# Sum over eight experts moved from TensorE to VectorE, and a new order of the whole program

## The chip, the cores and the metric

The program runs on all 8 cores of one Trainium2 chip. Each core handles one batch element (256 tokens of 128 features) and no core talks to another. The time is the device time of the slowest core in microseconds (us), the median over runs of one program. Each core has TensorE (PE), VectorE (DVE), ScalarE (ACT), GpSimd (POOL) and SyncE (SP), which here only starts DMAs; each engine takes its own instructions in a fixed order and waits on semaphores.

## The reference, cut to what matters

Two layers, each of attention and a feed-forward part, with normalised input and gated residuals:

```python
x = x + tanh(g_xattn[0]) * L0_xattn(layernorm(x), ctx, ctx)      # 16 heads of 8, causal
x = x + tanh(g_ffn[0])   * L0_ffn(layernorm(x), fp8 weight, ...) # row-wise fp8 quantising
x = x + tanh(g_xattn[1]) * L1_xattn(layernorm(x), ctx, wq, ..., rel_bias)  # 16 heads, bias by distance
x = x + tanh(g_ffn[1])   * L1_ffn(layernorm(x), wg, w1, w3)

def L1_ffn(x, wg, w1, w3):
    logits = x @ wg                          # 8 experts
    keep   = the two largest of each token
    gates  = softmax(where(keep, logits, -inf))
    h1, h3 = x @ w1[e], x @ w3[e]            # for every expert e
    ev     = silu(h1) * h3
    return sum over e of gates[:, e] * ev[e]
```

The change computes the last line in another way. All eight experts are computed for every token, so the sum has eight terms, six of which have a gate of zero.

## The kernel before, in words

**Tiles.** The 256 tokens are two blocks c = 0, 1 of 128 partitions. Attention works on score tiles of 128x512: in layer 0 with c = 0 on four heads (four units, one key block), elsewhere on two heads with both key blocks (eight units). Every unit passes F (first score product, PE), M (the row maximum, a reduction on DVE out of PSUM, L736), T (the maxima are transposed, PE), B (copied back), G (second score product, with the maximum taken off, PE), E (exponential, ACT, L475), W (POOL's causal mask in layer 0, L564; in layer 1 the product with the bias table `ebias`, on POOL L570 or DVE L842) and V (product with the values, PE, L989). OC copies the output, OT turns it, AT divides by the sums. `kT` and `qT` are PE transposes of keys and queries, split in three bf16 parts beforehand (`k0hi`, `k0rest`, `k0mid`, `k0low` and so on), `kc` and `qc` their copies out of PSUM.

**Between the layers.** `x1`, the statistics `x1s`, `xd`, `fp8` and `xsw` quantise the tokens, `ff` is the product, `x2` the residual, `q1p` the queries of layer 1. `dec` are the seven DVE steps that decode the fp8 weight.

**The experts.** `x3T` and `x3p` are the last attention projection, `x3` (L872) the residual, `lg` the logits, `rank`, `ge` and `gk` the gates. For each block c and each half t of the experts (four experts, 512 columns): `h1` (PE), `th` (tanh, ACT), `si` (DVE, L793), `h3` (PE), `ev` (DVE, L798). Then `dg` makes four diagonal matrices of gates, on ACT for t = 0 and on POOL for t = 1 (L603), and `acc` adds diagonal times `ev` into a PSUM tile, four float32 products for each half, which appear as eight instructions (L1103). `y` (L878) scales the sum, adds `x3`, and its DMA goes out.

**The order.** Nothing is scheduled by a tool at build time: the text `TOKENS` lists every step once (`name.indices`, with `@engine` where it isn't at home, and `+n` for n blank products of 256 columns ahead of it on PE). Each engine goes through the list and takes its own steps, so the list sets every queue. Every step waits for the semaphore counts of the steps it reads from (`done`), and PE waits for a PSUM bank to be emptied (`take`); banks are dealt in the order of the list. The `WARM` blank products of 512 columns stand ahead of all PE work.

**The bias table.** `tabT`, `tabtr`, `tab`, `distp` and `dist` make a 16x512 table of bias by distance. SP writes it to memory (`bias_by_distance`) and reads it back as `ebias` in four DMAs of 768 KB (heads 4g to 4g+3 each), which W of layer 1 waits for by group. SP's queue is written out by hand; `w1` stands between the write and the four reads, `w3` behind them.

## Time and profile before

| | |
|---|---|
| median of 3 runs | 75.73 us (75.58 to 76.15) |
| the profiled execution's own time | 75.57 us |
| its slowest core: span | 73.8 us (the 8 cores: 71.4 to 73.8) |
| last `y` ends | 71.85 us after the span's start |
| busy: PE, DVE, ACT, POOL | 62.6, 57.3, 48.2, 44.7 us |

The profile is of the slowest core of one execution. The time is the span and 1.8 us around it. All positions below are microseconds from the start of the span. A line number is one of the kernel before. "Idle" in brackets behind a row is how long the engine had nothing, and what released it. An instruction's duration contains a part that overlaps with the next one where that does not depend on it, so a row of several merged instructions is shorter than their sum.

### The profile page before, as it was taken

The numbers are of one execution on the slowest core, as the hardware profiler recorded it, in microseconds if no ns is written. First come the engines' busy times: TensorE is split into PE (matmuls) and PEld (weight loads), VectorE is DVE, ScalarE is ACT, GpSimd is POOL, SyncE is SP. The second block draws the span as 40 slices with busy tenths as digits, with TensorE's granted clock in tenths as the row PEclk, the third lists the DMA queues.
The fourth block names the chain that finished last, engine by engine and source line by source line (L and its number), as shares of the span: only waits on it lengthen the run. The fifth ranks groups of instructions, "written<-read, shape, count | busy, mean of one in ns | idle before, by whom it ended". The sixth has DMA issues, their size and how long they took to land.

```text
span 73.8 us, 1988 instructions; the slowest of 8 cores (71.4 to 73.8 us)
## 1 busy us (share of the span) xinstructions
PE 62.6 (85%) x628; PEld 39.5 (53%) x628; DVE 57.3 (78%) x173; ACT 48.2 (65%) x108; POOL 44.7 (60%) x88
## 2 busy tenths in 40 slices
PE   2999959999897897964799769999999998999960
PEld 0335346867546673632456357466666446647550
DVE  5891973899899689958899999897565887579820
ACT  0784698698829899298667948565946565139100
POOL 6886297024697436445423999989795766065800
PEclk9999985799999999997579999999999999999999
DMA  0871300599999999992000000000000000000101
GB/s 1 130 189 11 96 14 18 137 188 175 200 202 219 215 192 196 251 270 57 0 9 0 0 0 0 0 9 0 0 0 9 0 0 0 0 0 4 36 9 36
DMA packets 6762, 5.30 MB, mean 72 GB/s; under 512 B 1072, under 2 KB 6704, under 8 KB 6752
## 3 DMA queue, kind: packets, MB, share of 16 engines
q1 hardware_dynamic: 6464, 5.04, 32.8%
q10 hardware_dynamic: 288, 0.13, 1.0%
q8 instruction: 6, 0.10, 0.5%
q14 instruction: 4, 0.03, 0.2%
HBM read 5.01 MB, written 0.16 MB: 70 GB/s over the span
## 4 chain that ended last, share of the span: by engine, by line
PE 62%; DVE 22%; issue 7%; ACT 4%; POOL 1%; DVEq 0%; POOLq 0%
PE pO L989 8%; PE pO L1110 7%; PE pS L947 6%; PE pO L1103 5%; DVE qx L736 5%; PE pC L918 3%; PE pE L970 3%; PE pC L1094 3%; PE pS L1088 2%; PE pC L1088 2%; PE pE L1094 2%; PE pC L957 2%; PE pS L945 2%; PE pS L934 2%; PE pS L937 2%
## 5 line engine op out<-in xcount | busy, mean ns | idle before, releaser
L736 DVE TENSOR_REDUCE qx<-pS 128x2 bf16<-128x512 f32 (+1 forms) x28 | 18.8, 691 | 2.2 <-PE pS L943 1.0
L475 ACT ACTIVATE probs<-pE 128x512 f32<-128x512 f32 x24 | 14.1, 598 | 3.4 <-PE pE L970 3.0
L570 POOL TENSOR_TENSOR probs<-probs,ebias 128x512 f32<-128x512 f32 x12 | 14.9, 1271 | 0.9 <-ACT probs L475 0.9
L989 PE MATMUL pO<-probs,vals 128*9 128x128 f32 x224 | 9.1, 274 | 0.1
L564 POOL TENSOR_SCALAR_AFFINE_SELECT probs<-probs 128x256 f32<-128x256 f32 (+1 forms) x12 | 5.8, 488 | 5.0 <-ACT probs L475 4.9
L970 PE MATMUL pE<-qB,kS 128*128 128x128 bf16 x96 | 8.5, 219 | 0.0
L947 PE MATMUL pS<-kS,qA 128*128 128x256 bf16 x32 | 6.7, 302 | 1.0 <-ACT qA L401 0.5
L970 PEld LDWEIGHTS pE<-qB,kS 128*128 128x128 bf16 x96 | 6.0, 97 | 1.7 <-issue 0.8
L1110 PE MATMUL pO<-blank 128*128 128x512 bf16 x12 | 5.3, 632 | 1.4 <-POOL blank L484 1.4
L989 PEld LDWEIGHTS pO<-probs,vals 128*9 128x9 f32 x224 | 4.6, 89 | 3.1 <-issue 1.6
L401 ACT ACTIVATE kS<-pC 64x512 bf16<-64x512 bf16 x10 | 5.9, 590 | 0.3
L538 POOL TENSOR_TENSOR rs<-rs,minus_half 128x1 f32<-128x1 f32 x6 | 3.4, 566 | 4.1 <-DVE rs L652 3.8
L603 POOL TENSOR_SCALAR diag<-idf,gk 128x128 f32<-128x128 f32 x8 | 4.8, 614 | 1.6 <-DVE gk L777 1.6
L918 PE MATMUL pC<-idb,qx 128*128 128x128 bf16 x24 | 3.1, 274 | 2.3 <-POOL qx L558 1.4
L957 PE MATMUL pC<-idb,qx 128*128 128x128 bf16 x32 | 4.3, 219 | 0.5 <-DVE rd L745 0.4
L1103 PEld LDWEIGHTS pO<-ev,diag 128*128 128x128 f32 x32 | 3.9, 191 | 1.4 <-issue 1.4
L401 ACT ACTIVATE qB<-pC 128x256 bf16<-128x256 bf16 x10 | 3.8, 382 | 1.2 <-PE pC L957 1.2
L1103 PE MATMUL pO<-ev,diag 128*128 128x128 f32 x32 | 4.2, 279 | 0.1
L401 ACT ACTIVATE o<-pO 128x256 f32<-128x256 f32 x6 | 2.3, 383 | 2.9 <-PE pO L989 2.9
L947 PEld LDWEIGHTS pS<-kS,qA 128*128 128x128 bf16 x32 | 2.1, 100 | 3.3 <-issue 1.8
L1110 PEld LDWEIGHTS pO<-blank 128*128 128x128 bf16 x12 | 1.6, 144 | 4.2 <-issue 2.8
L918 PEld LDWEIGHTS pC<-idb,qx 128*128 128x128 bf16 x24 | 2.3, 124 | 2.7 <-issue 1.7
(194 smaller groups left out, 147.3 us busy)
## 6 DMA issues: line engine op xcount, KB each, us to landing
ebias<-bias_by_distance SPq DMA_DIRECT2D x4, 768.0 KB, 13.8
w_s<-w SPq DMA_DIRECT2D x2, 512.0 KB, 12.2
ctxn<-ctx_n ACTq DMA_DIRECT2D x2, 64.0 KB, 2.8
x_s<-x SPq DMA_DIRECT2D x2, 64.0 KB, 2.7
ctxt<-ctx_t SPq DMA_DIRECT2D x1, 128.0 KB, 3.3
out<-y SPq DMA_DIRECT2D x2, 64.0 KB, 1.6
wk_s<-wk SPq DMA_DIRECT2D x1, 64.0 KB, 3.0
wv_s<-wv SPq DMA_DIRECT2D x1, 64.0 KB, 2.9
```

The costliest lines, as they stand in the source:

```text
L401: nc.scalar.activation(dst, src, ACT.Copy, scale=scale).then_inc(sems[counter(kind, *at_)], 1)
L475: nc.scalar.activation(dst, bank("G", *at_)[:, :], ACT.Exp, scale=1.0 if layer else SCALE).then_inc(sems[counter(*item)], 1)
L564: signal(pool.affine_select(out=pu, in_=pu, compare_op=ALU.is_ge, fill=0.0, base=0, pattern=[[0, HG if c == 0 else 2], [1, P]], channel_mu ...
L570: signal(pool.tensor_tensor(probs[1, c][:, u], probs[1, c][:, u], bias_of(c, u), ALU.mult), *item)
L736: signal(v.tensor_reduce(dst, bank("F", layer, c, u)[:, :].rearrange("p (n k) -> p n k", n=len(hs)), AX.X, ALU.max, negate=True), "M", lay ...
L918: last = tr(dst[:, a * P:(a + 1) * P], stack_of(qx[layer], c * H + 8 * hf + 2 * a), idb[:, :])
L947: last = mm(dst[:, j * S:(j + 1) * S], q[:, u, :], k[:, h, :], start=True, stop=True)
L957: last = tr(dst[:, a * P:(a + 1) * P], stack_of(qx[layer], c * H + HG * g + 2 * a), idb[:, :])
L970: last = mm(dst[:, (2 * j + kb) * P:(2 * j + kb + 1) * P], k[:, h, tokens(kb)], q[:, u, :], start=True, stop=True)
L989: last = mm(psum["O", 0][32 * j:32 * j + DH + 1, g * P:(g + 1) * P], vals[layer][:, kb, HG * g + j, :], src, start=(kb == 0), stop=(kb == ...
L1103: last = mm(psum["O", 0][:, 0:D], diag[:, c, t, j, :], ev[:, c, t, j * D:(j + 1) * D], start=(t == 0 and j == 0), stop=(t == 1 and j == 3))
L1110: mm(psum["O", 0][:, :], blank[:, 0:P], blank[:, :], start=True, stop=True)
```

## The change: what it does

It takes out `dg` and `acc`. Instead DVE has sixteen steps `mx.c.t.j`: the first of a block multiplies 128 columns of `ev` with the gate of their expert (one value for each token), the seven others multiply and add the running sum `mixed`, each waiting for the one before. `y` reads `mixed` in place of PSUM and stands for both blocks at the end. `WARM` goes from 12 to 8, and 26 blank products of 256 columns stand at seven places of the list. The four reads of `ebias` stand ahead of `w1`. The list is another one: 18 steps go from DVE to ACT, 15 from ACT to DVE, 7 from POOL to DVE (five of them W of layer 1) and 7 from DVE to POOL (two of them W).

```diff
-WARM = 12
+WARM = 8
 TOKENS = """
-k0hi.0 q0stat.0.0 k0rest.0 q0stat.0.1 k0mid.0@dve k0low.0 q0stat.0.2@pool q0d.0 k0dup.0 kT.0.0.1 v0.0 q0stat.1.0 rmax
+q0stat.0.0 k0hi.0 q0stat.0.1 k0rest.0 z0 q0stat.0.2 k0dup.0 k0mid.0 q0d.0 v0.1 q0stat.1.0 pow.0.0 qhi.0.0 v0.0
+qdup.0.0 q0stat.1.1 qrest.0.0 k0low.0@pool kT.0.0.1+6 k0hi.1 q0d.1 kT.0.0.0 k0rest.1 qmid.0.0@act qlow.0.0 k0mid.1
...
-STEPS = dict(dg=4, fv=3, fc=3, consts=3)
+STEPS = dict(fv=3, fc=3, consts=3)
...
-        y, diag = sb("y", [P, NT, D]), sb("diag", [P, NT, 2, 4, P])
+        y, mixed = sb("y", [P, NT, D]), sb("mixed", [P, NT, D])
...
             load(dist_d, dist[:, :], "distw")
-            load(w1_s[:, :, :], w1.rearrange("e i o -> i e o"), "ldw1")
             sp.wait_ge(sems["distw"], TOTAL["distw"])
             for g in range(NG):
                 spread = bass.AP(dist_d.tensor, HG * g * 2 * S, [[1, P], [2 * S, HG], [1, W]])
                 load(ebias[:, HG * g:HG * (g + 1), :], spread, f"table{g}")
+            load(w1_s[:, :, :], w1.rearrange("e i o -> i e o"), "ldw1")
             load(w3_s[:, :, :], w3.rearrange("e i o -> i e o"), "ldw3")
...
-                elif kind == "dg":
-                    c, t = at_
+                elif kind == "mx":
+                    c, t, j = at_
                     dve.wait_ge(*done("gk", c))
-                    for j in range(4):
-                        signal(v.tensor_scalar(diag[:, c, t, j, :], idf[:, :], gk[:, c, 4 * t + j:4 * t + j + 1], None, ALU.mult), *item)
+                    dve.wait_ge(*done("ev", c, t))
+                    part, gate = ev[:, c, t, j * D:(j + 1) * D], gk[:, c, 4 * t + j:4 * t + j + 1]
+                    if t == 0 and j == 0:
+                        signal(v.tensor_scalar(mixed[:, c, :], part, gate, None, ALU.mult), *item)
+                    else:
+                        dve.wait_ge(*(done("mx", c, t, j - 1) if j else done("mx", c, 0, 3)))
+                        signal(v.scalar_tensor_tensor(out=mixed[:, c, :], in0=part, scalar=gate, in1=mixed[:, c, :],
+                                                      op0=ALU.mult, op1=ALU.add), *item)
...
-                    dve.wait_ge(*done("acc", c, 1))
-                    signal(v.scalar_tensor_tensor(out=y[:, c, :], in0=psum["O", 0][:, 0:D], scalar=sc[:, c:c + 1], in1=x3[:, c, :],
+                    dve.wait_ge(*done("mx", c, 1, 3))
+                    signal(v.scalar_tensor_tensor(out=y[:, c, :], in0=mixed[:, c, :], scalar=sc[:, c:c + 1], in1=x3[:, c, :],
...
-                elif kind == "acc":
...
-                    for j in range(4):
-                        last = mm(psum["O", 0][:, 0:D], diag[:, c, t, j, :], ev[:, c, t, j * D:(j + 1) * D],
-                                  start=(t == 0 and j == 0), stop=(t == 1 and j == 3))
-                    signal(last, *item)
```

**Place 1: DVE from the queries' first parts to the first row maximum** (L736 `TENSOR_REDUCE` before, L728 in the change; `kS` and `qA` are the copies `kc` and `qc`, `rq` is `qrest`, `qx<-rq,qx` is `qlow`). Before:

```order
L836 TENSOR_SCALAR d<-x_s,mv 128x128
L809 COPY kS<-pE 64x4x128
L670 SCALAR_TENSOR_TENSOR rq<-d,rs,qx 128x128
L624 TENSOR_TENSOR rk<-ctxn,kx 128x128
L809 CAST qx<-rq 128x16x2x8
L809 CAST kx<-rk 128x32x8
L670 SCALAR_TENSOR_TENSOR rq<-d,rs,qx 128x128
L809 COPY kS<-pE 64x4x128
L809 COPY kx<-kx 128x16x16
L674 TENSOR_TENSOR qx<-rq,qx 128x16x8
L809 COPY qA<-pS 128x512 x2
L809 COPY kS<-pC 64x4x128
```

And in the change:

```order
L662 SCALAR_TENSOR_TENSOR rq<-d,rs,qx 128x128
L613 CAST kx<-ctxn 128x16x8
L828 TENSOR_SCALAR d<-x_s,mv 128x128
L616 TENSOR_TENSOR rk<-ctxn,kx 128x128
L666 TENSOR_TENSOR qx<-rq,qx 128x16x8
L801 COPY kS<-pE 64x4x128 x2
L801 COPY qA<-pS 128x512
L662 SCALAR_TENSOR_TENSOR rq<-d,rs,qx 128x128
L801 COPY kx<-kx 128x16x16
L801 CAST qx<-rq 128x16x2x8
L728 TENSOR_REDUCE qx<-pS 128x4
```

The first queries are prepared ahead of the first key copy instead of behind it, and the first maximum comes after one query copy instead of two.

**Place 2: DVE at the end, from the logits' maxima of the last block.** Before:

```order
L773 TENSOR_REDUCE rank<-above 128x8
L793 SCALAR_TENSOR_TENSOR probs<-probs,pS 128x512
L777 SCALAR_TENSOR_TENSOR gk<-rank,ge 128x8
L793 SCALAR_TENSOR_TENSOR probs<-probs,pS 128x512
L878 SCALAR_TENSOR_TENSOR y<-pO,sc,x 128x128
L798 TENSOR_TENSOR ev<-probs,pE 128x512
L781 TENSOR_REDUCE gs<-gk 128x1
L798 TENSOR_TENSOR ev<-probs,pE 128x512
L784 RECIPROCAL gr<-gs 128x1
L788 TENSOR_TENSOR sc<-gr,rsq 128x1
L878 SCALAR_TENSOR_TENSOR y<-pO,sc,x 128x128
```

And in the change, from the second `si` of the last block on:

```order
L785 SCALAR_TENSOR_TENSOR probs<-probs,pS 128x512
L849 SCALAR_TENSOR_TENSOR mixed<-ev,gk,mixed 128x128
L773 TENSOR_REDUCE gs<-gk 128x1
L849 SCALAR_TENSOR_TENSOR mixed<-ev,gk,mixed 128x128
L790 TENSOR_TENSOR ev<-probs,pE 128x512
L849 SCALAR_TENSOR_TENSOR mixed<-ev,gk,mixed 128x128
L776 RECIPROCAL gr<-gs 128x1
L849 SCALAR_TENSOR_TENSOR mixed<-ev,gk,mixed 128x128 x3
L780 TENSOR_TENSOR sc<-gr,rsq 128x1
L849 SCALAR_TENSOR_TENSOR mixed<-ev,gk,mixed 128x128 x3
L876 SCALAR_TENSOR_TENSOR y<-mixed,sc,x 128x128 x2
```

Seven steps of the sum stand behind the last `ev`, three of them of block 0, and both `y` come last.

**Place 3: SP behind the small loads.** Before, and in the change:

```order
L367 DMA bias_by_distance<-dist 16x512
L367 DMA w_s<-w 128x8x128
L367 DMA ebias<-bias_by_distance 128x4x384 x4
L367 DMA w_s<-w 128x8x128
L367 DMA out<-y 128x128 x2
```

```order
L368 DMA bias_by_distance<-dist 16x512
L368 DMA ebias<-bias_by_distance 128x4x384 x4
L368 DMA w_s<-w 128x8x128 x2
L368 DMA out<-y 128x128 x2
```

The reads of `ebias` wait for nothing but the write. The step `dist` that the write waits for stood ahead of the first score products of layer 0 and now stands behind the last transposed maxima of that layer.

## Rows read from the trace of the kernel before

**Rows 1.** The page: span, busy time, granted clock of TensorE in 40 slices.

```profile
span 73.8 us, 1988 instructions; the slowest of 8 cores (71.4 to 73.8 us)
PE 62.6 (85%) x628; PEld 39.5 (53%) x628; DVE 57.3 (78%) x173; ACT 48.2 (65%) x108; POOL 44.7 (60%) x88
PEclk9999985799999999997579999999999999999999
```

**Rows 2.** Busy time by stage: stretch, its length, busy time (instructions) of each engine.

```profile
0.00:12.65 12.65, 10.18 (x49) 5.22 (x50) 8.19 (x29) 8.34 (x19) 9.21 (x29) 0.91 0.34 67
12.65:24.64 11.99, 10.87 (x131) 7.52 (x129) 10.71 (x27) 9.33 (x21) 5.86 (x13) 0.95 0.95 184
24.64:36.12 11.48, 8.75 (x120) 5.95 (x121) 9.62 (x40) 9.53 (x21) 5.14 (x13) 0.92 0.79 178
36.12:56.02 19.90, 17.96 (x228) 11.79 (x230) 16.77 (x35) 13.71 (x33) 16.48 (x16) 0.96 0.01 2
56.02:63.49 7.47, 7.01 (x74) 4.15 (x67) 5.76 (x23) 4.19 (x10) 4.13 (x11) 1.00 0.00 0
63.49:71.85 8.36, 7.78 (x40) 4.87 (x38) 6.26 (x21) 3.10 (x8) 3.84 (x9) 1.00 0.04 11
```

**Rows 3.** Timeline of the start: start, duration, engine, line, operation, idle before.

```profile
1.40 5.30 PE L1110 MATMUL pO<-blank 128*128 128x512 bf16 x12 [1.40 <-POOL blank L484]
4.10 1.04 ACT L401 ACTIVATE kS<-blank 64x1024 f32<-64x1024 f32 x1
7.40 0.43 DVE L809 COPY kS<-pE 64x512 bf16<-64x512 bf16 x1 [1.62 <-PE pE L908]
9.27 0.61 PE L918 MATMUL pS<-idb,qx 128*128 128x128 bf16 x8 [0.19 <-POOL qx L558]
12.65 0.70 DVE L736 TENSOR_REDUCE qx<-pS 128x4 bf16<-128x512 f32 x1 [0.86 <-PE pS L943]
```

**Rows 4.** Groups by line and shape, VectorE and GpSimd: count, busy us, mean ns.

```profile
L878 DVE SCALAR_TENSOR_TENSOR y<-pO,sc,x 128x128 f32<-128x128 f32 x2 | 0.7, 348 | 1.2 <-PE pO L1103 1.2
L842 DVE TENSOR_TENSOR probs<-pE,ebias 128x512 f32<-128x512 f32 x4 | 2.7, 686 | 1.2 <-ACT pE L475 1.2
L570 POOL TENSOR_TENSOR probs<-probs,ebias 128x512 f32<-128x512 f32 x12 | 14.9, 1271 | 0.9 <-ACT probs L475 0.9
```

**Rows 5.** Timeline: a three-operand step and its follower, maxima in a row, steps beside GpSimd.

```profile
24.64 0.35 DVE L859 SCALAR_TENSOR_TENSOR x<-at,tg,x_s 128x128 f32<-128x128 f32 x1 [0.54 <-DVE at L748]
25.02 0.29 DVE L646 BATCH_NORM_STATS2 bn<-x 128x6 f32<-128x128 f32 x1
36.12 2.70 DVE L736 TENSOR_REDUCE qx<-pS 128x2 bf16<-128x512 f32 x4 [0.18 <-PE pS L947]
44.54 1.89 DVE L736 TENSOR_REDUCE qx<-pS 128x2 bf16<-128x512 f32 x3
32.92 0.60 DVE L859 SCALAR_TENSOR_TENSOR x<-at,tg,x_s 128x128 f32<-128x128 f32 x1
40.40 8.67 POOL L570 TENSOR_TENSOR probs<-probs,ebias 128x512 f32<-128x512 f32 x7
41.81 1.22 DVE L674 TENSOR_TENSOR qx<-rq,qx 128x128 bf16<-128x128 f32 x1
```

**Rows 6.** Timeline of SP's queue (start, time in the queue), then landing of `ebias`.

```profile
11.46 0.33 SPq L367 DMA_DIRECT2D bias_by_distance<-dist  x1
13.06 2.53 SPq L367 DMA_DIRECT2D ebias<-bias_by_distance  x4
DMA to landing us min/median/max: 8.3/13.8/18.3
```

**Rows 7.** Timeline of the end, VectorE and TensorE.

```profile
63.49 0.29 DVE L872 TENSOR_TENSOR x<-x,pC 128x128 f32<-128x128 f32 x1 [0.63 <-PE pC L1075]
69.33 2.02 PE L1103 MATMUL pO<-ev,diag 128*128 128x128 f32 x16
69.36 0.69 DVE L798 TENSOR_TENSOR ev<-probs,pE 128x512 f32<-128x512 f32 x1
```

More of the change, by code:

```diff
@@ new lines @@
+pow.1.0 E.0.1.4 W.0.1.4 xsw.0 E.0.1.5 W.0.1.5 V.0.1.1 OC.0.1.0 kT.1.0.0 kc.1.0.0.1 kc.1.0.0.0@dve W.0.1.6 ff.0 x2.0
+OT.0.1.0 AT.0.1.0.0 W.0.1.7 x2s.0.0 x2s.0.1 V.0.1.2 x2T.0 V.0.1.3 x2c.0 q1p.0 x2s.0.2 AT.0.1.0.1 OC.0.1.1 OT.0.1.1
+pow.2.0 qhi.1.0@act qdup.1.0 qrest.1.0 AT.0.1.1.0 AT.0.1.1.1 woT woTg qmid.1.0@act x1.1 qlow.1.0@pool kT.1.1.1
+kc.1.1.1.0 kc.1.1.1.1 x1s.1.0 x1s.1.1 xd.1.0 wogp xd.1.1 x1s.1.2@pool wogc xd.1.2 xd.1.3 qT.1.0.1+4 v1p fp8.1.0
+fp8.1.1 pow.1.1 qc.1.0.1@act v1c fp8.1.2 fp8.1.3@pool xsw.1 F.1.0.6 M.1.0.6 qT.1.0.0 F.1.0.7 M.1.0.7 qc.1.0.0@act
@@ new lines @@
+W.1.0.2 M.1.1.2 M.1.1.3 V.1.0.1 B.1.1.0 W.1.0.5@dve F.1.1.4 E.1.0.4 W.1.0.7 F.1.1.5 G.1.1.0 W.1.0.4@dve T.1.1.1
+OC.1.0.0 G.1.1.1 M.1.1.4 W.1.0.6 V.1.0.2 V.1.0.3 M.1.1.5 T.1.1.2 E.1.1.0 B.1.1.1@dve G.1.1.2 E.1.1.1 W.1.1.1@dve
+OC.1.0.1 OT.1.0.0 OT.1.0.1 B.1.1.2@dve F.1.1.6 AT.1.0.0.0 W.1.1.0 AT.1.0.1.0 AT.1.0.0.1 AT.1.0.1.1 G.1.1.4 M.1.1.6
+F.1.1.7 E.1.1.2 G.1.1.3 E.1.1.4 W.1.1.2 W.1.1.4 M.1.1.7 E.1.1.3 W.1.1.3@dve aT.0 V.1.1.0 G.1.1.5 aTc.0 T.1.1.3
+B.1.1.3@dve x3T.0 x3p.0 E.1.1.5 x3.0 V.1.1.1 G.1.1.6 x3s.0.0 x3s.0.1 G.1.1.7 x3c.0 W.1.1.5 E.1.1.6 x3s.0.2@pool lg.0
@@ L81 @@
+th.1.1 mx.1.0.0 si.1.1 mx.1.0.1 gsum.1.0 h3.1.1 mx.1.0.2 ev.1.1 mx.1.0.3 gsum.1.1 mx.1.1.0 mx.0.1.2 mx.1.1.1 rs3.1.1
+rs3.1.2 gsum.1.2 mx.1.1.2 mx.0.1.3 mx.1.1.3 y.0 y.1
 """.split()
@@ L433, in experts @@
                                          scale=rs[3][:, c:c + 1]).then_inc(sems[counter("ge", c)], 1)
-                elif kind == "dg":
-                    act.wait_ge(*done("gk", c))
-                    for j in range(4):
-                        copy(diag[:, c, t, j, :], idf[:, :], "dg", c, t, scale=gk[:, c, 4 * t + j:4 * t + j + 1])
             for item in ORDER:
@@ L450, in _ @@
                     weights(kind)
-                elif kind in ("th", "ge", "dg"):
+                elif kind in ("th", "ge"):
                     experts(kind, *at_)
@@ L598, in _ @@
                     signal(pool.tensor_tensor(nmr[:, one], nm1[:, one], rs[3][:, one], ALU.mult), *item)
-                elif kind == "dg":
-                    c, t = at_
-                    pool.wait_ge(*done("gk", c))
-                    for j in range(4):
-                        signal(pool.tensor_scalar(diag[:, c, t, j, :], idf[:, :], gk[:, c, 4 * t + j:4 * t + j + 1], None, ALU.mult), *item)
         @block.vector
@@ L847, in _ @@
                     signal(v.tensor_tensor(x1b[:, c, :], x1[:, c, :], b8g[:, :], ALU.add), *item)
-                elif kind == "dg":
-                    c, t = at_
+                elif kind == "mx":
+                    c, t, j = at_
                     dve.wait_ge(*done("gk", c))
-                    for j in range(4):
-                        signal(v.tensor_scalar(diag[:, c, t, j, :], idf[:, :], gk[:, c, 4 * t + j:4 * t + j + 1], None, ALU.mult), *item)
+                    dve.wait_ge(*done("ev", c, t))
[6 more added lines that the diff above has]
+                                                      op0=ALU.mult, op1=ALU.add), *item)
                 elif kind == "x1":
@@ L1095, in experts @@
                               start=True, stop=True), *item)
-                elif kind == "acc":
-                    if t == 0:
-                        take(item, done("y", c))
-                    pe.wait_ge(*done("dg", c, t))
-                    pe.wait_ge(*done("ev", c, t))
-                    for j in range(4):
-                        last = mm(psum["O", 0][:, 0:D], diag[:, c, t, j, :], ev[:, c, t, j * D:(j + 1) * D],
-                                  start=(t == 0 and j == 0), stop=(t == 1 and j == 3))
-                    signal(last, *item)
             pe.wait_ge(sems["filled"], 2)
```

64 lines of the change are left out of this document (26 added, 38 removed).

## The prediction, written before the changed kernel was run

> **What bounds the kernel now.** I read the page first, then the busy time by stage, then the timeline of DVE against the chain of waits. PE is busy for 62.6 of 73.8 us and DVE for 57.3 [rows 1], so no engine is full over the whole span, and each stage has to be read for itself. The stages are cut at four steps of DVE: the first row maximum (12.65), x1 of block 0 (24.64), the first maximum of layer 1 (36.12), x3 of block 0 (56.02), x3 of block 1 (63.49), and the end of the last y (71.85) [rows 2]. In the first stage DVE works 8.19 of 12.65 us. In the next three it is near full: 10.71 of 11.99, 9.62 of 11.48, 16.77 of 19.90. POOL carries 16.48 us of the 19.90. In the last two DVE has 1.7 and 2.1 us to spare, and PE is full (7.01 of 7.47, 7.78 of 8.36). The last piece is plain: the last ev starts at 69.36, sixteen PE instructions from 69.33 follow one another for 2.02 us, then comes y [rows 7]. So the end hangs on PE and the middle on DVE and POOL.
>
> **What the change is worth, stage by stage.** The sum is made against the profiled execution, whose time of 75.57 us is 1.8 us over its span; it lies 0.16 us under the median of 75.73.
>
> *Prices.* The new steps occur nowhere before. The nearest rows are y and x1, three-operand steps on 128x128, at 0.35 us [rows 4, 5]. A step that waits for the one ahead of it starts 0.38 us after that one (x1 at 24.64, its statistics at 25.02), and independent steps overlap: four maxima take 2.70 and three take 1.89, with 0.69 for the last one, so that each of the others adds 0.60 to 0.67 [rows 5], 0.08 us less than it takes alone. I use 0.61. I take 0.27 us for a sum step that has another step between itself and its predecessor, and 0.38 where it has not, so some 0.30 us on average, 4.8 us for sixteen. A score product with the bias costs DVE 0.61 us in a row (0.69 alone) and POOL 1.27 [rows 4].
>
> *Up to the first maximum: 3.1 us less.* Twelve blanks end at 6.70, 0.44 us each at this clock [rows 3]. Eight of 512 and six of 256 columns make 11 of the old size, so they end at 6.3, and the key transposes start there. Keys are ready sooner: z0 takes ACT 1.04 us and now stands first, to about 4.3; two copies of keys and a subtraction on POOL, each about the 0.43 of the kS copy, give 5.6 [rows 3]. What held DVE was its order: it waited 1.62 us for the first key product (to 7.40), and the queries behind it came late, so that the query transposes started at 9.27 [rows 3]. Now the queries are ahead of that wait. The transposes end at about 7.0 and, behind two blanks, the queries' at 7.8; two key copies end at 7.8 and the query copy near 8.1. Three more steps stand before the first maximum, 0.35 each as in rows 4 if nothing holds them up and half a microsecond longer in all if POOL does, as it does in rows 5: 9.1 to 9.7, and with a late ACT 10.0. I take 9.5 in place of 12.65.
>
> *First maximum to x1 of block 0: 0.7 us less.* Five of seven decode steps and three copies leave DVE, at about 0.28 us each (the 0.35 of rows 4 less the overlap), 2.2 us; four larger copies come, at 0.35 (the 0.43 of rows 3 less the overlap) 1.4, and a short reduction. Busy time goes from 10.71 to 10.0, and I keep the idle 1.3 us.
>
> *x1 to the first maximum of layer 1: 0.6 us more.* At the same prices four net decode steps (1.1 us) and three more key copies (1.05) arrive, and three small steps (0.85) leave: busy 9.62 to 10.9, idle from 1.9 to 1.2, together 12.1 us.
>
> *To x3 of block 0: 0.3 us more.* DVE does five products with the bias in place of three in this stage (1.2 us), two more copies of maxima and one of queries, less three others: 16.77 becomes 18.0. POOL, whose twelve products took 14.9 us [rows 4], has nine, so the wait for it shrinks, and idle 3.1 us becomes 2.2.
>
> *To x3 of block 1: 0.7 us less.* One product with the bias (0.61) and two sum steps (0.6) come, one output copy (0.34) goes to ACT: DVE 6.5 us busy and 0.3 idle, 6.8 in place of 7.47. PE, which was full, loses eight of its diagonal instructions here, half of the 2.02 us of rows 7, and gets seven blanks of 256 columns, which at full clock are a quarter of the first ones' 0.44 each.
>
> *To the end: 1.4 us more.* PE would be done early: the second half of block 0's sum, eight instructions or half of the 2.02 us of rows 7, stood ahead of the last h3 and is gone. But DVE must now do, from x3 of block 1 to the start of the last ev, seven sum steps (1.9 us), four long steps (2.4) and a dozen short ones (1.9), 6.2 us where it was 5.87. Here I take the long ones at 0.61, the sum steps at 0.27 and the short ones at 0.16. From there on the last ev (0.61), seven sum steps (2.1) and two y (0.27, 0.35) make 3.3 us, against 2.49 before. Together 9.5; the busy time of the stage, 6.26 [rows 2], with fourteen sum steps gives 10.4. I take 9.8 in place of 8.36.
>
> *Behind the last y: 0.2 us more*, because both outputs are issued one behind the other.
>
> *At nothing:* the diagonals on ACT and POOL (they ran beside PE; in the middle nothing waits for them), and w1 behind the tables. Of the other blanks I take no gain: the clock fell in the 40 slices at two places [rows 1], which the first four of layer 1's blanks might shorten.
>
> The sum is -3.1 - 0.7 + 0.6 + 0.3 - 0.7 + 1.4 + 0.2 = -2.0 us: 73.6 us. The start may give 2.7 to 3.8, the middle stages may each be off by 0.5, the sum steps 4.3 to 5.7 us in all: its own range is 72.4 to 74.8.
>
> **Where POOL and DVE meet.** The trace shows that a DVE step with both inputs in SBUF is held up beside POOL. The same three-operand step took 0.35 us at 24.64 and 0.60 at 32.92, and a subtraction took 1.22 us at 41.81 inside POOL's long row of bias products, where steps that read PSUM kept their length [rows 5]. The sum steps have both inputs in SBUF; in the last stages POOL has only short steps left (3.84 us busy before, more than half of it diagonals that are taken out [rows 2]), so I add about 0.3 us, in the 9.8. The Trainium skill, page "SBUF — State Buffer", section on the engine and DMA ports, says that VectorE and GpSimd take a port pair under an exclusive lock for a whole instruction, and that a VectorE step with two SBUF inputs takes it against a GpSimd step that reads SBUF. By that rule moving a sum from PSUM to such steps is the wrong direction wherever GpSimd is busy; the rows at 32.92 and 41.81 agree with it.
>
> **The rivals.**
>
> *1. The sum steps are held up (slower than before).* Place: the sixteen steps of both blocks, all on DVE's path. Each costs what the subtraction of rows 5 cost, or half the way there, 0.35 to 1.22: with 0.5 us more for each of the fourteen of the last stage it is 73.6 + 7 = 80.6. It decides against the change from 0.2 us each (73.6 + 2.8 = 76.4). For it: the rows above. Against it: POOL's products with the bias stand ahead of the first sum step in its own queue, and the remaining steps of POOL before them are few. Chance 0.10, at 77 or more. This is what the skill's lock would make of it if POOL were busy there.
>
> *2. The start does not give its 3 us.* The first maximum comes at 9.5, but what follows waits for ACT (it gets more copies) or for PE at its lower clock: the granted clock fell to half in slices 6 to 8 [rows 1], and fewer products early could lengthen that. Then half of the gain is lost: 75.1 to 75.8. For it: four of the moved copies are on ACT. Against it: ACT has 2.7 us free in the stage up to x1 [rows 2]. Chance 0.20.
>
> *3. The bias table is late.* The four reads were issued from 13.06, 1.6 us after the write at 11.46, and landed 8.3 to 18.3 us after their issue [rows 6]; the last two are 3.3 to 5 us apart, about 4 us a table. Now the write comes about 3 us behind x1, near 24, so the last table lands at about 43. POOL takes its first product of the last group fourth in its queue, at about 42.5. The five products queued behind it, and the values of block 0 that wait for it, have about 2 us of slack. Every microsecond beyond 45 then counts in full: at 47 the time is 75.6. For it: the reads begin 12.5 us later. Against it: nothing else is in the queue in front of them now. Chance 0.08.
>
> *4. More than I count.* The blanks keep the clock up over slices 19 to 21 [rows 1], and DVE's idle time in the middle falls under 1.5 us: 71.0 to 72.4. Chance 0.12.
>
> *5. It does what I say:* 0.50.
>
> **How the numbers follow.** 73.6 is the likeliest case's. From case 4's upper half to case 2's end, 72.0 to 75.9, about two in ten are left out. The measurement can tell about 1% from no change: faster is below 74.97, slower above 76.49. Faster: 0.50 + 0.12 and about 0.08 of cases 2 and 3, 0.70. The same: the rest of case 2 and part of case 3, 0.17. Slower: case 1 and the rest of 3, 0.13.
>
> **What would show it.** In the profile of the changed kernel: the first row maximum at 9 to 10 us; x1 of block 0 near 21; the first maximum of layer 1 near 33; x3 of the blocks near 53 and 60; the last y near 70; sum steps of 0.35 us; DVE the last engine on the chain, with no idle time of note behind x3 of block 1; DVE's busy time up by 5 us or more to 62 to 63, PE's down by 2. It is wrong if DVE waits as much as before in the middle, if sum steps exceed 0.5 us on average, if POOL waits for a table DMA, or if PE still ends the chain.

## The result: 72.18 in place of 75.72 us

The changed kernel takes 72.18 us (72.0 to 72.35, four runs) beside 75.72 (75.58 to 76.15, four runs) on the same chip: a ratio of 0.9523, 95% interval 0.9477 to 0.9569. The profiled execution took 72.24 us itself, 3.3 less than that of before. (A program here is now and then in a slower state; the ratios use its other runs alone, so that a ratio can differ from that of two medians.) The page of its slowest core, core 3:

```profile
span 70.3 us, 1976 instructions; the slowest of 8 cores (69.2 to 70.3 us)
PE 57.6 (82%) x618; PEld 36.2 (52%) x618; DVE 59.6 (85%) x186; ACT 44.6 (64%) x103; POOL 37.4 (53%) x80
PEclk9999999999999999999999999999999999999995
```

Against [rows 1] PE is 5 us less busy, POOL 7.3 less and DVE 2.3 more. The dips of TensorE's clock are gone but for the last slice, where PE has nothing left to do. Busy time by stage, cut at the same steps of DVE as [rows 2] (stretch, length, then PE, PEld, DVE, ACT, POOL, granted clock, DMA share, GB/s):

```profile
0.00:8.74 8.74, 7.34 (x44) 4.49 (x44) 7.12 (x26) 6.52 (x14) 5.83 (x20) 1.00 0.35 73
8.74:19.60 10.86, 10.69 (x137) 7.43 (x136) 10.16 (x23) 9.83 (x26) 9.07 (x22) 1.00 0.07 18
19.60:31.83 12.23, 10.75 (x137) 6.70 (x136) 10.02 (x44) 9.73 (x24) 5.78 (x14) 1.00 0.51 92
31.83:51.12 19.29, 16.99 (x222) 11.30 (x225) 16.63 (x38) 12.81 (x29) 12.14 (x13) 1.00 0.71 165
51.12:58.51 7.39, 7.37 (x83) 4.56 (x76) 6.38 (x23) 3.68 (x8) 2.64 (x7) 1.00 0.01 2
58.51:68.07 9.56, 4.50 (x12) 1.75 (x11) 9.33 (x36) 2.06 (x4) 1.93 (x6) 1.00 0.00 1
```

| stage | before | after, predicted | after | change, predicted | change |
|---|---|---|---|---|---|
| to the first maximum | 12.65 | 9.5 | 8.74 | -3.1 | -3.91 |
| to x1 of block 0 | 11.99 | 11.3 | 10.86 | -0.7 | -1.13 |
| to the first maximum of layer 1 | 11.48 | 12.1 | 12.23 | +0.6 | +0.75 |
| to x3 of block 0 | 19.90 | 20.2 | 19.29 | +0.3 | -0.61 |
| to x3 of block 1 | 7.47 | 6.8 | 7.39 | -0.7 | -0.08 |
| to the end of the last y | 8.36 | 9.8 | 9.56 | +1.4 | +1.20 |
| behind it, to the span's end | 1.95 | 2.15 | 2.23 | +0.2 | +0.28 |

**The same two executions, core by core.** Each side's time is that of its slowest core, so I also cut the other cores at the same steps. This is the start on core 2 of before, its fastest, which the prediction did not look at (VectorE, TensorE); the same steps on core 5 are in [rows 3]:

```profile
1.40 4.17 PE L1110 MATMUL pO<-blank 128*128 128x512 bf16 x12 [1.40 <-POOL blank L484]
6.05 0.43 DVE L809 COPY kS<-pE 64x512 bf16<-64x512 bf16 x1 [0.28 <-PE pE L908]
10.65 1.30 DVE L736 TENSOR_REDUCE qx<-pS 128x4 bf16<-128x512 f32 x2 [0.40 <-PE pS L943]
```

The same twelve blank products take 4.17 us here and 5.30 on core 5; what DVE waits for them is 0.28 and 1.62. So the first maximum lies at 10.65 to 12.65 on the eight cores of before. In the changed kernel it lies at 8.74 or 8.75 on seven and at 8.81 on the eighth. TensorE and VectorE there, on the slowest core:

```profile
1.40 3.59 PE L1098 MATMUL pO<-blank 128*128 128x512 bf16 x8 [1.40 <-POOL blank L481]
4.79 1.49 PE L890 MATMUL pE<-blank 128*128 128x256 bf16 x6
6.07 0.97 PE L906 MATMUL pE<-idb,kx 128*128 128x128 bf16 x8
6.45 0.29 DVE L666 TENSOR_TENSOR qx<-rq,qx 128x128 bf16<-128x128 f32 x1
6.78 0.77 DVE L801 COPY kS<-pE 64x512 bf16<-64x512 bf16 x2
8.74 0.70 DVE L728 TENSOR_REDUCE qx<-pS 128x4 bf16<-128x512 f32 x1
```

DVE has work of its own until 6.74 and no idle time in front of its key copy: the first half of the keys is ready by then on every core. The keys' eight transposes take 0.64 us on core 6 and 0.97 here, and the spread ends there. On the fastest core of each side the start gives 10.65 - 8.74 = 1.91 us; the other 2.0 of the table's 3.91 are what the slowest core of before lost against its fastest: 1.13 to its longer blanks (core 7, with blanks of 5.30 us as well, has its first maximum at 11.91), and 0.7 to the lower clock of the products behind them, which core 5 alone had (0.59 to 0.63 us for rows that take 0.38 on core 2). Over the whole span the fastest core of each side gains 2.2 us (71.4 to 69.2), the slowest 3.5 (73.8 to 70.3).

The middle stage has the opposite. It takes 20.17 us on core 2 of before (19.90 to 20.17 on all eight), and in the changed kernel 18.24 on its fastest core and 19.29 on its slowest. GpSimd on cores 6 and 3, the products with the bias:

```profile
40.05 6.27 POOL L567 TENSOR_TENSOR probs<-probs,ebias 128x512 f32<-128x512 f32 x5 [0.52 <-ACT probs L472]
47.10 3.88 POOL L567 TENSOR_TENSOR probs<-probs,ebias 128x512 f32<-128x512 f32 x3 [0.78 <-ACT probs L472]
```

```profile
43.65 3.73 POOL L567 TENSOR_TENSOR probs<-probs,ebias 128x512 f32<-128x512 f32 x3 [0.99 <-DMA ebias<-bias_by_distance]
```

On core 6 five products follow one another. On core 3 the row is cut by 0.99 us of waiting for the last quarter of the table, and x3 of block 0 comes 1.1 us later than on core 6. Each core's table comes at its own time: POOL's row is cut at this product on five of the eight, by 0.28 to 0.99 us (on one of them, by 0.56, the wait is put down to ACT's step, which had long been done), and not on the other three.

### The profile page after: what moved, and what is told of

The parts are those of the page before. It is cut to its first block, busy times and chain, and to the rows that moved or that the text cites. A ratio compares the mean times of both kernels' runs of the same rounds, so it can differ in the third digit from the quotient of the medians.

```text
span 70.3 us, 1976 instructions; the slowest of 8 cores (69.2 to 70.3 us)
## 1 busy us (share of the span) xinstructions
PE 57.6 (82%) x618; PEld 36.2 (52%) x618; DVE 59.6 (85%) x186; ACT 44.6 (64%) x103; POOL 37.4 (53%) x80
## 4 chain that ended last, share of the span: by engine, by line
PE 41%; DVE 30%; issue 15%; POOL 6%; ACT 3%; DVEq 1%; POOLq 0%
PE pO L987 6%; POOL probs L567 6%; PE pO L1098 5%; PE pS L945 4%; DVE qx L728 4%; PE pE L968 4%; DVE mixed L849 3%; PE pS L935 3%; PE pS L943 3%; PE pC L955 2%; DVE ev L790 2%; DVE kS L801 2%; PE pE L890 2%; PE pC L996 2%; ACT probs L472 2%
## 5 line engine op out<-in xcount | busy, mean ns | idle before, releaser
L728 DVE TENSOR_REDUCE qx<-pS 128x2 bf16<-128x512 f32 (+1 forms) x28 | 18.5, 691 | 0.6 <-PE pS L943 0.3
L567 POOL TENSOR_TENSOR probs<-probs,ebias 128x512 f32<-128x512 f32 x9 | 11.3, 1274 | 4.9 <-ACT probs L472 3.8
L472 ACT ACTIVATE probs<-pE 128x512 f32<-128x512 f32 x21 | 12.1, 597 | 1.7 <-PE pE L968 1.6
L945 PE MATMUL pS<-kS,qA 128*128 128x256 bf16 x32 | 6.0, 270 | 1.0 <-DVE qx L728 0.4
L834 DVE TENSOR_TENSOR probs<-pE,ebias 128x512 f32<-128x512 f32 x7 | 4.7, 686 | 0.4
L849 DVE SCALAR_TENSOR_TENSOR mixed<-ev,gk,mixed 128x128 f32<-128x128 f32 x14 | 4.5, 348 | 0.3
L472 ACT ACTIVATE pE<-pE 128x512 f32<-128x512 f32 x7 | 4.2, 594 | 1.0 <-PE pE L968 1.0
L1098 PE MATMUL pO<-blank 128*128 128x512 bf16 x8 | 3.6, 631 | 1.4 <-POOL blank L481 1.4
L955 PE MATMUL pC<-idb,qx 128*128 128x128 bf16 x32 | 4.4, 219 | 0.2
L402 ACT ACTIVATE kS<-pC 64x512 bf16<-64x512 bf16 x6 | 3.5, 589 | 0.1
L996 PE MATMUL pC<-idf,o 128*128 128x128 f32 x16 | 3.2, 288 | 0.2 <-ACT o L402 0.2
L943 PE MATMUL pS<-kS,qA 128*128 128x256 bf16 x16 | 3.0, 272 | 0.0
```

Of the source, the lines that this page charges most:

```text
L402: nc.scalar.activation(dst, src, ACT.Copy, scale=scale).then_inc(sems[counter(kind, *at_)], 1)
L472: nc.scalar.activation(dst, bank("G", *at_)[:, :], ACT.Exp, scale=1.0 if layer else SCALE).then_inc(sems[counter(*item)], 1)
L567: signal(pool.tensor_tensor(probs[1, c][:, u], probs[1, c][:, u], bias_of(c, u), ALU.mult), *item)
L728: signal(v.tensor_reduce(dst, bank("F", layer, c, u)[:, :].rearrange("p (n k) -> p n k", n=len(hs)), AX.X, ALU.max, negate=True), "M", lay ...
L849: signal(v.scalar_tensor_tensor(out=mixed[:, c, :], in0=part, scalar=gate, in1=mixed[:, c, :], op0=ALU.mult, op1=ALU.add), *item)
L943: last = mm(dst[:, j * S:(j + 1) * S], q[:, u, :], k[:, h, :], start=False, stop=(j == 1), skip_group_check=True)
```

## The experiments

The changed kernel is called the change here.

**1. The sum alone, both ways.** The first kernel is the change with the sum as it was, the second is the kernel before with the sum on DVE.

```diff
 # old_sum_new_order: the change's list
-mx.0.0.0 ... mx.1.1.3
+dg.0.0 dg.0.1@pool ... acc.0.0 ... acc.0.1 ... dg.1.1@pool ... dg.1.0 ... acc.1.0 acc.1.1
 # new_sum_old_order: the list of before
-dg.c.t
-acc.c.t
+mx.c.t.0 mx.c.t.1 mx.c.t.2 mx.c.t.3
```

> The changed kernel's order and engines, but the sum over the experts again by diagonals (ScalarE for t = 0, GpSimd for t = 1) and TensorE products, both y at their old kind of place. My theory: the whole gain comes from the order, and moving the sum costs about 1.2 us in the last stage (8.36 to 9.56 us), so this kernel is faster than the change by 0.5 to 1.2 us, 71.0 to 71.7 us. The rival, that the sum on VectorE is itself a part of the gain because TensorE was full at the end, gives 73 us or more.

> The kernel before with one edit: the sum on VectorE, its four steps standing where each TensorE sum stood; 12 first blanks, w1 ahead of the table, the old order. My theory: sixteen steps in groups of four that wait for one another cost VectorE 0.38 us each in the last two stages, where it has 1.7 and 2.1 us to spare, against 2 us of TensorE products taken out behind the last ev: 76.0 to 77.5 us, slower than before. The rival (the sum's move is worth something by itself) gives 74 to 75 us.

Measured: 72.2 us (71.74 to 72.97), ratio to the kernel before 0.9587 (0.9458 to 0.9717), for the old sum in the new order, and 78.99 (78.76 to 80.62), 1.0511 (1.032 to 1.0703), for the new sum in the old order. The first lies between its two expected ranges, the second above both of its own. With the old sum the end hangs on ACT, which makes the diagonals of t = 0, and then on PE as in [rows 7]:

```profile
64.60 1.26 ACT L401 ACTIVATE diag<-idf,gk 128x128 f32<-128x128 f32 x4
65.96 2.02 PE L1109 MATMUL pO<-ev,diag 128*128 128x128 f32 x16 [1.13 <-issue]
68.14 0.35 DVE L885 SCALAR_TENSOR_TENSOR y<-pO,sc,x 128x128 f32<-128x128 f32 x1 [1.72 <-PE pO L1109]
```

It ends the last y at 68.49 on its slowest core, the change at 68.07, and the two times are the same within the runs. Core by core they are not the same. From x3 of block 1 to the end of the last y the old sum takes 10.3 us on all eight cores, the new one 9.55 or 9.56. Behind the last y 0.2 us of that is lost again (2.0 against 2.2), and the shortest core's span is 69.6 or 69.7 us in each of the four runs with the old sum, 69.1 or 69.2 in each of the four of the change. So moving the sum is worth half a microsecond on an undisturbed core, which the slowest core's time hides, as that also contains the wait for the bias table, which differs from one execution to the next (its middle stage is 18.85 us with the old sum and 19.29 in the change). My theory that the move had made the last stage longer (8.36 to 9.56) fails: in the new list the old sum is longer still, so it is the list that lengthens this stage.

In the old order the move costs 3.3 us. There the steps stand in blocks of four in which each waits for the one before:

```profile
65.72 1.80 DVE L848 SCALAR_TENSOR_TENSOR mixed<-ev,gk,mixed 128x128 f32<-128x128 f32 x4
72.71 1.81 DVE L848 SCALAR_TENSOR_TENSOR mixed<-ev,gk,mixed 128x128 f32<-128x128 f32 x4
```

That is 0.45 us a step, where I had 0.38. In the change, where other steps stand between or two blocks' sums alternate, three take 0.88 (below), 0.29 each. The stages behind x3 of block 0 and block 1 are 1.0 and 3.0 us longer than in [rows 2].

**2. Half of it.** The change with block 0 summed on DVE and block 1 by diagonals on PE:

```diff
-gk.1 ev.1.0 h1.1.1 mx.0.1.1 th.1.1 mx.1.0.0 si.1.1 mx.1.0.1 ... mx.1.1.3 y.0 y.1
+gk.1 dg.1.1@pool ev.1.0 h1.1.1 mx.0.1.1 th.1.1 dg.1.0 si.1.1 gsum.1.0 h3.1.1 mx.0.1.2 ev.1.1 acc.1.0 acc.1.1 ... y.0 y.1
```

> The changed kernel, with block 0 summed on VectorE and block 1 on TensorE by diagonals (ScalarE t = 0, GpSimd t = 1). If VectorE alone sets the last stage (9.33 us busy of 9.56), taking eight steps of 0.30 us from it and putting 1 to 2 us of TensorE products behind the last ev gives 70.0 to 71.0 us. If the end then hangs on the diagonals (GpSimd 2.4 us from the gates on) or on the products, it gives 71.5 to 72.3 us.

Measured: 71.01 us (70.41 to 71.22), ratio 0.9437 (0.9318 to 0.9555). The last stage takes 8.13 or 8.14 us on all eight cores in place of 9.56. While PE sums block 1 for 2.02 us, DVE finishes block 0; in the change PE's last product there ends at 63.0, and DVE works alone for five more microseconds. VectorE of the change at the end:

```profile
64.59 0.68 DVE L790 TENSOR_TENSOR ev<-probs,pE 128x512 f32<-128x512 f32 x1
65.66 0.88 DVE L849 SCALAR_TENSOR_TENSOR mixed<-ev,gk,mixed 128x128 f32<-128x128 f32 x3
66.67 0.88 DVE L849 SCALAR_TENSOR_TENSOR mixed<-ev,gk,mixed 128x128 f32<-128x128 f32 x3
67.46 0.61 DVE L876 SCALAR_TENSOR_TENSOR y<-mixed,sc,x 128x128 f32<-128x128 f32 x2
```

The range that was expected, 70.0 to 71.0, was missed by 0.01 us. The end hangs on the diagonals, as the other case had it, but without its price: in the hybrid PE waits for those of ACT (ACT, then PE, on its slowest core),

```profile
62.76 1.27 ACT L401 ACTIVATE diag<-idf,gk 128x128 f32<-128x128 f32 x4
64.12 2.02 PE L1109 MATMUL pO<-ev,diag 128*128 128x128 f32 x16 [1.13 <-ACT diag L401]
```

and the last ev, from 64.00 on, is ready while the first products run. The intervals of the two ratios, the hybrid's and the change's, overlap; the stage of 8.14 us on every core is the firmer evidence.

**3. The products with the bias.** The change with three of its seven DVE products back on POOL, so that the split is twelve to four as before:

```diff
-W.1.0.5@dve ... W.1.0.4@dve ... W.1.1.3@dve
+W.1.0.5 ... W.1.0.4 ... W.1.1.3
```

> The changed kernel with three of the seven products with the bias on VectorE back on GpSimd, so that GpSimd has twelve and VectorE four as before. If GpSimd was what set the middle of the kernel before (16.48 of 19.90 us busy), the stage up to x3 of block 0 grows by 1.5 to 3 us and the time is 73.5 to 75 us. If VectorE sets it, the stage shrinks by up to 1.8 us and the time is 71 to 72 us.

Measured: 75.78 us (75.69 to 76.42, eleven runs), ratio 1.0029 (1.0002 to 1.0057): the whole gain is gone, and a little more than the 73.5 to 75 us expected. GpSimd on core 4, whose clock was undisturbed (1.00) in these stages:

```profile
40.05 8.63 POOL L567 TENSOR_TENSOR probs<-probs,ebias 128x512 f32<-128x512 f32 x7 [0.52 <-ACT probs L472]
49.54 4.96 POOL L567 TENSOR_TENSOR probs<-probs,ebias 128x512 f32<-128x512 f32 x4 [0.87 <-ACT probs L472]
```

Its first row starts where that of the change's core 6 starts, at 40.05, and holds seven products instead of five, 8.63 us for 6.27. The second ends at 54.50 instead of 50.98. The values' products on PE wait for POOL behind them, 3.6 us in three waits (1.88 and 0.60 in the rows below, and 1.09), and DVE waits 2.9 us for PE:

```profile
46.48 0.62 PE L987 MATMUL pO<-probs,vals 128*9 128x128 f32 x16 [1.88 <-POOL probs L567]
47.70 0.63 PE L987 MATMUL pO<-probs,vals 128*9 128x128 f32 x16 [0.60 <-POOL probs L567]
48.58 0.29 DVE L801 COPY qB<-pC 128x256 bf16<-128x256 bf16 x1 [2.41 <-PE pC L955]
```

On core 6 of the change PE waits for POOL at none of these places. DVE had less to do, 14.93 us in place of 16.58 up to x3 of block 0, and that stage became longer, so it is not DVE that sets it. Between these two cores, 4 and 6, the stages up to x3 of block 0 and from there to x3 of block 1 differ by 20.70 and 8.55 against 18.24 and 7.40: 3.6 us in all. This is what the split is worth in the change's list. Every product that POOL gives up brings the end of its rows forward by some 1.2 us (3.52 for three), and the rows are what PE and then x3 wait for. On five other cores of this execution the clock fell in the middle stage as well, which made it another 1.0 to 1.2 us longer there; the 3.6 are free of that.

**4. The same split in the kernel before.** There a product on DVE must stand ahead of the score product that takes its PSUM bank next, so the three are put there:

```diff
-G.1.0.4 ... E.1.0.4 ... W.1.0.5 ... W.1.0.4 ... E.1.1.3 ... W.1.1.3
+G.1.0.4 W.1.0.5@dve ... E.1.0.4 W.1.0.4@dve ... E.1.1.3 W.1.1.3@dve
```

> The kernel before with three of its twelve bias products of POOL (W.1.0.4, W.1.0.5, W.1.1.3) on DVE, each placed ahead of the score product that takes its bank next; nothing else differs. In the changed kernel the same three steps were worth 3.6 us. Theory A: the old order has the same limit by POOL (12 products of 1.27 us) and gains most of it: 72.5 to 74.0. Theory B: in the old order DVE is near full in that stage (16.77 of 19.90 us), three products more make it 18.6, and POOL's slack is of no use: 75.0 to 77.0. The share of the split in the change's gain is then only what it protects, not what it gives.

Measured: 77.76 us (76.88 to 79.26), ratio 1.0317 (1.017 to 1.0464): slower. The middle stage is 22.61 us where it was 20.17 on most cores of before. Waits in that stage (what waited for what: us, times, longest):

```profile
POOL probs L570 <- ACT probs L475: 7.0, 4, 3.6
PEld pE L977 <- DVE probs L842: 2.8, 4, 1.1
PE pE L977 <- DVE probs L842: 1.4, 2, 0.8
```

POOL now waits 7.0 us for work, and PE waits 4.2 us for DVE to empty the banks of the scores, a wait of 0.2 us in the profile of before. For a product on POOL, ACT writes the exponential to SBUF; for one on DVE it leaves it in its PSUM bank, which stays taken until DVE's queue comes to the product. So the split pays in the change's list and costs in this one. That the place of the DVE products in the list decides it is argued from these waits; no run moves them. Neither theory held: the cost is larger than B's upper end, 77.0, and by another mechanism than DVE's busy time.

**5. The new start alone.** The kernel before with the change's order up to the first maximum. In `new_start` everything else follows as before; in `new_start_table_late` the six steps of the table come behind layer 0's products too, and its four reads ahead of `w1`.

```diff
 # new_start: up to M.0.0.0 as in the change, then as before
+q0stat.0.0 k0hi.0 ... qc.0.0.0 ... M.0.0.0
 # new_start_table_late, beside it
-M.0.0.0 ... rmax tabT tabtr tab ... distp dist
+V.0.0.0 rmax ... F.0.1.5 tabT ... M.0.1.5 tabtr ... x1.0 tab ... fp8.0.3 distp dist
```

> The kernel before, with its old sum, its old order and w1 ahead of the table, but every step up to and including the first row maximum in the changed kernel's order and on its engines, with 8 blanks of 512 and 8 of 256 columns (one key copy, kc.0.1.0.1, is put directly behind). If the start is worth what it moved the first maximum by (12.65 to 8.74) and the rest only slides, 72.2 to 73.2 us. If the rest absorbs it (the other steps of the table, the decode steps and the copies that now stand behind the first maximum delay the next ones), 74 to 75.5 us, and the gain needs the later order too.

> The kernel before with the changed order up to the first row maximum, as new_start, which took 77.8 us; now the six steps of the table (rmax, tabT, tabtr, tab, distp, dist) stand behind the products of layer 0 and x1, as in the change, and the four reads stand ahead of w1. Theory A: the new start is worth its 3.9 us only if the table's chain is out of PE's queue; with it out, the second maximum follows the first within 1 us, x1 of block 0 comes at 20.5 to 22 in place of 26.2, and the time is 72.5 to 74.0. Theory B: what follows the first maximum in the old order needs its copies and decode steps on DVE as they were, so the gain is eaten before x1: 75.0 or more, with x1 at 24 or later.

Measured: 77.79 us (77.25 to 78.11), ratio 1.0267 (1.0218 to 1.0317), slower than either case that I had written down, and 75.31 (74.76 to 77.58), ratio 1.0068 (1.0017 to 1.012). In `new_start` (VectorE, TensorE, ACT):

```profile
14.51 0.70 DVE L736 TENSOR_REDUCE qx<-pS 128x4 bf16<-128x512 f32 x1 [5.00 <-PE pS L950]
10.84 0.19 PE L1035 MATMUL pC<-idf,tabT 16*32 16x16 f32 x1 [1.91 <-ACT tabT L459]
11.29 1.79 PE L1040 MATMUL pC<-onehot_s,tab 32*16 32x512 f32 x2 [0.26 <-ACT tab L401]
```

The first maximum is at 8.74 on seven cores, as in the change, but the second waits 5.00 us. PE's queue holds the table's two products ahead of the next query transposes; they wait for ACT, and once the clock has fallen (slices 7 to 9 of that page show 5) the second takes 1.79 us, where it takes 1.01 to 1.03 at full clock. With the table late the second maximum comes at 10.23 and x1 of block 0 at 21.15 on all cores, in place of 22.29 to 24.64. Then the gain shrinks: the stage behind it takes 12.85 us, 13.88 on the slowest core where the clock fell, and was 11.15 to 12.05. There (TensorE, VectorE):

```profile
23.38 1.01 PE L1040 MATMUL pC<-onehot_s,tab 32*16 32x512 f32 x2 [0.46 <-ACT kS L401]
27.20 0.23 DVE L809 COPY qzT<-pC 128x128 bf16<-128x128 bf16 x1 [2.11 <-PE pC L1047]
```

The table's product and its copy on ACT now stand in front of the values' work, and the copy of the quantised tokens waits 2.11 us. Theory A held for x1 of block 0 and failed for the time.

> The two kernels above in one: the kernel before with the changed order up to the first maximum, the table's steps late and its reads ahead of w1, and the three bias products on DVE; sum of the experts on PE as before. If start and split add up: the sum of both differences to the kernel before. If they are alternatives (each takes the same wait away): no more than 0.5 us below the better of the two. If it comes to 72.2 or less, these two parts are all of the change's gain and the rest of the new list is worth nothing; at 73 or more the rest of the list is worth about a microsecond.

Measured: 77.2 us (76.62 to 77.23), ratio 1.0301 (1.0217 to 1.0385). x1 of block 0 lies at 21.14 to 21.50, and the middle stage takes 22.56 to 23.04 us, where it took 20.10 to 20.32 without the split: it costs the same 2.5 us here. The two parts add up, as in the first case of the expectation (1.0068 times 1.0317 is 1.0387), though to a loss. The two parts of the change that carry its gain are each worth nothing or less in the old list, and so are both together. Against 72.18 us the rest of the new list is worth some 5 us beside them, where I had expected about one. The gain belongs to the list as a whole. Which of its other moves make room for them, I did not take apart.

**6. The table's reads.** The change with `w1` ahead of the reads again, and the change with the six steps of the table earlier:

```diff
 # w1_first
             load(dist_d, dist[:, :], "distw")
+            load(w1_s[:, :, :], w1.rearrange("e i o -> i e o"), "ldw1")
 # table_early
-V.0.0.0 rmax ... F.0.1.5 tabT ... M.0.1.5 tabtr ... tab ... fp8.0.3 distp dist
+M.0.0.2 rmax ... tabT ... T.0.1.0 tabtr ... k1mid.0 tab ... F.0.1.5 distp ... OC.0.0.1 dist
```

> The changed kernel with one edit: w1 again ahead of the four reads of the bias table. The table's last quarter, which landed at 43.5 us and kept GpSimd waiting 0.99 us, then lands about 2.6 us later. If the table is at the edge of the path, GpSimd's queue and the values of block 0 behind it slip by the same amount, less about 1 us of slack: 73.2 to 74.5 us. If that wait is covered, as VectorE's load says, the time stays within 0.4 us of the change's 72.2.

> The changed kernel with the six steps that make the bias by distance some 3 us earlier in the list (nothing else moved). The last quarter of the table then lands near 41 us in place of 43.5, and GpSimd's wait of 0.99 us for it is gone. If that wait was on the path (TensorE waited 1.1 us for the product behind it), 71.2 to 71.8 us. If VectorE sets that stage anyway, 72.0 to 72.4 us, or a little more for ScalarE's and TensorE's earlier work.

Measured: 72.67 us (72.44 to 72.82), 0.9666 (0.9597 to 0.9736), and 71.96 (71.8 to 72.05), 0.9523 (0.9497 to 0.9549). With w1 first, six cores wait for the table, 0.70 to 1.30 us, and the time is 0.5 us longer, less than the expected 1.0 to 2.3 and more than the 0.4 of the other case: the load is issued inside the time that SP waits for the write anyway (`w1` at 21.85, the reads at 24.29 on the slowest core). With the table early the write is at 19.88 instead of 21.56, POOL waits for it on no core, and the middle stage is 18.12 to 18.28 us on all eight. But the table's steps now stand where layer 0 is full: the stage to x1 takes 11.8 instead of 10.8. One microsecond is paid in one place on all cores and saved in another on the slowest; the 0.2 left over is not measurable.

**7. The blanks of layer 1.** The change without the 18 blanks at five places behind the start:

```diff
-qT.1.0.1+4 ... q1p.1+4 ... T.1.1.0+3 ... OT.1.1.1+3 ... x3p.1+4
+qT.1.0.1 ... q1p.1 ... T.1.1.0 ... OT.1.1.1 ... x3p.1
```

> The changed kernel without the 18 blank products that stand in layer 1 (the eight of 256 columns at the start stay). If they hold TensorE's clock up, the granted clock falls to half in two or more of slices 17 to 21, as it did before, and again behind x3 of block 0, and the time rises by 0.4 to 1.5 us, 72.6 to 73.7 us. If the clock holds without them, they only cost TensorE 1.9 us where it has room, and the time is 72.0 to 72.3 us.

Measured: 71.95 us (71.7 to 72.06), ratio 0.9515 (0.9487 to 0.9543), with a granted clock of 1.00 in every stage up to x3 of block 1 on seven cores. On core 7, which is not the slowest, it is 0.95 and 0.94 in the two stages of layer 1; in each of the five runs the lowest mean clock of a core is 0.94 to 0.95, and in the four of the change none is under 0.963. So the blanks may hold the clock of a single core, and for the time they are worth nothing and cost nothing. Nor did they hold it in experiment 3, where they were all in place, PE waited for POOL, and the clock of five cores was 0.92 in the middle stage. That fits the view that the dips of [rows 1] are gone with the idle stretches of PE in the old list, which no run tests by itself.

**8. The best of it.** The hybrid of experiment 2 with the table early and without the late blanks.

> The hybrid (sum of block 0 on DVE, of block 1 by diagonals on PE), with the table's six steps 3 us earlier and without the blank products of layer 1. Each of the two gave nothing measurable alone (71.95 against 72.2). Theory: the end is set by the same chain as in hybrid, so 70.6 to 71.2. Rival: with the end shorter by 1.2 us the middle's 0.2 us earlier x3 passes through: 69.9 to 70.6.

Measured: 70.82 us (70.64 to 71.04, six runs), ratio 0.9469 (0.9419 to 0.952), beside a kernel before that ran a little faster on this chip. It is faster than the kernel before, 1.4 us under the change's median (from another chip; the intervals of the two ratios overlap), and no faster than the hybrid by anything that can be told. The end is the same: PE waits 1.13 us for ACT's diagonals and then does the sixteen products.

## Why the prediction held, and where it missed

The measured 72.18 us lies in the range of 72.0 to 75.9, near its lower end, and 0.2 us below the likeliest case's own range of 72.4 to 74.8. The sign, the last stage and what it said of sum steps were right; the size was 1.4 us short, and the time lies in the range of the fourth rival, "more than I count", which had a chance of 0.12. That rival's reasons did not come either: the late blanks are worth nothing to the time (experiment 7), and DVE's idle time in the middle was 2.66 us on the slowest core and 1.66 on the fastest, not under 1.5. Between the fastest cores the change gives 2.2 us, close to my 2.0, but that is luck: -3.1 stands there for -1.91 at the start, and +0.3 for -1.93 in the middle.

- **The start: term mis-sized, -3.1 for -3.91.** The mechanism was as told: queries ahead of the key copies, one copy instead of two before the maximum. The added half microsecond for steps held up by POOL did not come; the subtraction took 0.29 us, and the last three steps are 0.22 to 0.35 each. And the term was taken from one core. I read the 5.30 us of the blanks [rows 3] as their price; it was 4.17 on another core, and about half of the gain is that the slowest core's delay is gone. That the new order gives this start is shown by `new_start`: it moves the first maximum to 8.74 on seven cores of the old kernel too.
- **To x1: -0.7 for -1.13.** DVE's busy time was 10.16 where I had 10.0; the idle time was 0.7 and not the 1.3 that I kept. About 0.35 us of the gain is the slowest core's clock, 0.95 here: the other seven of before had 1.00 and took 11.62 to 11.64 us.
- **To layer 1: +0.6 for +0.75.** Held in sum, not in parts: busy 10.02 for 10.9, idle 2.2 for 1.2.
- **The middle: the step that failed.** I took +0.3, and it was -0.61 on the slowest core, -1.93 between the fastest cores. I charged the two more products to DVE (1.2 us) and let only 0.9 us of idle time go. In the change's list it is POOL's rows that this stage waits for, which my sum had no term for beyond that idle time: experiment 3 puts 3.6 us of this stage and the next on three of POOL's products. And DVE's busy time was 16.63 for 18.0 (its idle time on the slowest core 2.66 for 2.2), partly because its subtraction is no longer held up behind POOL: 0.28 us in the row below, 1.22 in [rows 5]. How much of the 1.93 us is TensorE's clock stays open. No core of before had this stage at full clock (0.86 to 0.96), though cores at 0.87 and at 0.92 took the same 20.17 us.

```profile
37.43 0.28 DVE L666 TENSOR_TENSOR qx<-rq,qx 128x128 bf16<-128x128 f32 x1
```

  It now stands ahead of POOL's first product with the bias, which starts at 38.37 on this core. The Trainium skill, page "SBUF — State Buffer", section "SBUF: two separate sides", says that this form and a GpSimd step that reads SBUF exclude each other; by this rule a step ahead of POOL's row runs at its own length and one inside it does not, and the trace agrees with both.
- **To x3 of block 1: -0.7 for -0.08.** DVE was 6.38 us busy, as I had it (6.5), but idle for 1.0 us and not for 0.3. PE was busy for 7.37 of 7.39, since it lost the eight diagonal products (1.1 us) and got as many blanks' time back (1.1 us for seven). The blanks are not what holds the stage, though: without them (experiment 7) PE is busy for 6.77 us and the stage takes 7.46. What it hangs on stays open.
- **To the end: +1.4 for +1.20.** Held. The fourteen three-operand steps of the kernel take 348 ns each, 4.5 us together in the row below, and 0.27 to 0.30 from one to the next as they overlap; thirteen of them stand in this stage. DVE is idle for 0.2 us of 9.56.

```profile
L849 DVE SCALAR_TENSOR_TENSOR mixed<-ev,gk,mixed 128x128 f32<-128x128 f32 x14 | 4.5, 348 | 0.3
```

- **Rival 1** (held up by POOL) did not come: 348 ns is what y took in [rows 4]. In the old order the steps cost 3.3 us, but by their dependence, at 0.45 us each, and not by POOL.
- **Rival 2** (half of the start lost) did not come in the change. It is what happens to the same start in the old list, experiment 5. (The slices 6 to 8 that I read as half the clock show 8, 5 and 7 in [rows 1]: it was at half in one of them.)
- **Rival 3** (a late table) came in part. I put the write near 24 and the last quarter's landing at about 43. The write came at 21.56 and the reads at 24.21; POOL waited up to 43.65, and I counted two microseconds of slack behind it. There was none: the wait of 0.99 us is 1.1 us of x3 on that core, hidden in a stage that got shorter.
- **What I said would show it:** DVE at 62 to 63 us (59.6) and PE down by 2 (down by 5) were off, and POOL's wait for the table was listed as a sign against it; it was there and did not decide.

## What to carry to other kernels

Where the time is that of the slowest core, cut the slowest and the fastest core at the same steps before pricing a stage: a wait that varies between cores is worth its worst case, and it is gone once other work covers it everywhere. When work moves from one engine to another, price the row that it leaves as well as the engine that gets it: in the middle stage here the row of POOL's products, some 1.2 us each, counted for more than the 0.6 us that each costs DVE. Test parts of a large reordering in both lists: here the split of the products is worth 3.6 us in the new list and costs 2.5 in the old one, the new start brings nothing there, and the part that gave the change its name is worth half a microsecond in the new list and costs 3.3 us in the old one.
